# Half a head as the unit of the second attention layer, with VectorE maxima over two PSUM banks

## The edit

The unit of work becomes half a head: 1024 queries, 8 query tiles, 32 maxima products, 26 score tiles and 13 value chunks of 256 columns. One VectorE reduction covers two neighbouring banks (2 x 402 columns) and frees both; the product of the second bank alone signals. Maxima, the turned maxima, the transfers into the query stack and `finish` are done per half head, each with half of bank 7. The probability buffers are half as wide and twice as many. The stack of a coming head is loaded in two parts, at the start of either half. Lags are counted anew: `LEAD` is 32 + 12 products of maxima (before (32 + 6) x 2), and at most one value chunk follows each score tile.

```diff
-NE = 2 * NT
-NX = NB * KT
+UNITS = 2 * NH
+UT = NT // 2
+UW = T // 2
+UB = UW // BLK
+NM = 4 * UT
+NX = UB * KT
 STACKS = 3
-PBS = 4
+PBS = 8
 SBANKS = 3
 MBANK = 3
-LEAD = NE + 6
-PV_LAG = 4
+MBANKS = 4
+LEAD = NM + 12
+PV_LAG = 3
+FIRST_LAG = 6
+FINISH_LAG = 6
...
-        PB = [k.sb(f"probs{i}", [P, T]) for i in range(PBS)]
-        mx = k.sb("row_max4", [P, NT, 4])
+        PB = [k.sb(f"probs{i}", [P, UW]) for i in range(PBS)]
+        mx = k.sb("row_max2", [P, UT, 2])
         mneg = k.sb("row_max_neg", [P, 32], F32R)
         mturn = [k.sb(f"row_max_turned{i}", [P, 32]) for i in range(2)]
-        OT = [k.sb(f"out_turned{i}", [P, NT, 32]) for i in range(2)]
-        rec = [k.sb(f"recip{i}", [P, NT, 1]) for i in range(2)]
+        OT = [k.sb(f"out_turned{i}", [P, UT, 32]) for i in range(2)]
+        rec = [k.sb(f"recip{i}", [P, UT, 1]) for i in range(2)]
...
-                put_max(0)
-                for h in range(1, NH):
-                    put_max(h)
-                    if h + STACKS - 1 < NH:
-                        sp.wait_ge(exp_ready, NX * h)
-                        load_stack(h + STACKS - 1)
-                        for i in range(CLEARS):
-                            clear.dma(sp, done)
-                            done += 1
+                for u in range(UNITS):
+                    put_max(u)
+                    h, half = divmod(u, 2)
+                    if h >= 1 and h + STACKS - 1 < NH:
+                        if half == 0:
+                            sp.wait_ge(exp_ready, 2 * NX * h)
+                        load_stack(h + STACKS - 1, 0 if half else UP)
+                        if half:
+                            for i in range(CLEARS):
+                                clear.dma(sp, done)
+                                done += 1
...
-                def row_max(m, half):
-                    h, e = divmod(m, NE)
-                    t, part = divmod(e, 2)
-                    if half == 0:
-                        if e == 0:
-                            pe.wait_ge(stack_loaded[h % STACKS], 192 * (h // STACKS + 1))
-                    piece = 2 * m + half
-                    if piece >= 4:
-                        pe.wait_ge(mx_used, piece - 3)
-                    keys = KEYS_OF[2 * part + half]
-                    pe.matmul(bank[MBANK + piece % 4][:, 0:KW], QS[h % STACKS][UP:UP + ROW_M, t * P:(t + 1) * P],
-                                   KS[h % STACKS][UP:UP + ROW_M, keys:keys + KW], start=True, stop=True).then_inc(mx_ready, 1)
+                def row_max(m):
+                    u, e = divmod(m, NM)
+                    h, half = divmod(u, 2)
+                    t, part = divmod(e, 4)
+                    t += half * UT
+                    if e == 0 and half == 0:
+                        pe.wait_ge(stack_loaded[h % STACKS], 192 * (h // STACKS + 1))
+                    if m >= MBANKS and m % 2 == 0:
+                        pe.wait_ge(mx_used, (m - MBANKS) // 2 + 1)
+                    keys = KEYS_OF[part]
+                    mm = pe.matmul(bank[MBANK + m % MBANKS][:, 0:KW], QS[h % STACKS][UP:UP + ROW_M, t * P:(t + 1) * P],
+                              KS[h % STACKS][UP:UP + ROW_M, keys:keys + KW], start=True, stop=True)
+                    if m % 2:
+                        mm.then_inc(mx_ready, 1)
 
                 def scores(x):
-                    h, i = divmod(x, NX)
-                    c, qb = divmod(i, NB)
+                    u, i = divmod(x, NX)
+                    h, half = divmod(u, 2)
+                    c, b = divmod(i, UB)
                     if i == 0:
-                        pe.wait_ge(mrow_loaded[h % 2], 64 * (h // 2 + 1))
+                        pe.wait_ge(mrow_loaded[u % 2], 64 * (u // 2 + 1))
                     if x >= SBANKS:
                         pe.wait_ge(exp_ready, x - SBANKS + 1)
                     n = ROW_M + 1
+                    tok = half * UW + b * BLK
                     pe.matmul(bank[x % SBANKS][:], KS[h % STACKS][0:n, c * P:(c + 1) * P],
-                              QS[h % STACKS][0:n, qb * BLK:(qb + 1) * BLK], start=True, stop=True).then_inc(score_ready, 1)
+                              QS[h % STACKS][0:n, tok:tok + BLK], start=True, stop=True).then_inc(score_ready, 1)
 
                 def values(user):
-                    h, c = divmod(user, KT)
+                    u, c = divmod(user, KT)
                     if c == 0:
-                        pe.wait_ge(vh_ready, h + 1)
-                        if h:
-                            pe.wait_ge(ot_ready, h)
-                    pe.wait_ge(exp_ready, NB * user + NB)
+                        pe.wait_ge(vh_ready, u // 2 + 1)
+                        if u:
+                            pe.wait_ge(ot_ready, u)
+                    pe.wait_ge(exp_ready, UB * user + UB)
                     probs = PB[user % PBS][:].rearrange("p (t q) -> p t q", q=P)
+                    cols = slice((u % 2) * UW // 4, (u % 2 + 1) * UW // 4)
                     for g in range(4):
-                        last = pe.matmul(bank[7][32 * g:32 * g + 32, :], VH[h % 3][:, c, :],
+                        last = pe.matmul(bank[7][32 * g:32 * g + 32, cols], VH[u // 2 % 3][:, c, :],
                                          probs[:, :, 32 * g:32 * g + 32], start=c == 0, stop=c == KT - 1)
                     last.then_inc(pv_done, 1)
 
                 for m in range(LEAD):
-                    for half in range(2):
-                        row_max(m, half)
-                x = 0
+                    row_max(m)
+                m = LEAD
                 chunks = 0
-                for m in range(LEAD, NE * NH + LEAD):
-                    until = min((m - LEAD + 1) * NX // NE, NX * NH)
-                    for half in range(2):
-                        if m < NE * NH:
-                            row_max(m, half)
-                        if x < until:
-                            scores(x)
-                            x += 1
-                    while x < until:
-                        scores(x)
-                        x += 1
-                    while chunks < KT * NH and NB * chunks + NB + PV_LAG * (2 if chunks % KT == 0 else 1) <= x:
+                for x in range(NX * UNITS):
+                    scores(x)
+                    until = min(LEAD + (x + 1) * NM // NX, NM * UNITS)
+                    while m < until:
+                        row_max(m)
+                        m += 1
+                    if chunks < KT * UNITS and UB * chunks + UB + PV_LAG + (0 if chunks % KT else FIRST_LAG) <= x + 1:
                         values(chunks)
                         chunks += 1
-                while chunks < KT * NH:
+                while chunks < KT * UNITS:
                     values(chunks)
                     chunks += 1
 
             @block.scalar
             def _(s):
-                for x in range(NX * NH):
-                    user, qb = divmod(x, NB)
-                    if qb == 0 and user >= PBS:
+                for x in range(NX * UNITS):
+                    user, b = divmod(x, UB)
+                    if b == 0 and user >= PBS:
                         s.wait_ge(pv_done, user - PBS + 1)
                     s.wait_ge(score_ready, x + 1)
-                    s.activation(PB[user % PBS][:, qb * BLK:(qb + 1) * BLK], bank[x % SBANKS][:], ACT.Exp,
+                    s.activation(PB[user % PBS][:, b * BLK:(b + 1) * BLK], bank[x % SBANKS][:], ACT.Exp,
                                  scale=1 / HD ** 0.5).then_inc(exp_ready, 1)
 
             @block.vector
             def _(v):
-                def finish(h):
-                    v.wait_ge(pv_done, KT * (h + 1))
-                    if h >= 2:
-                        v.wait_ge(on_ready, h - 1)
-                    v.transpose(OT[h % 2][:].rearrange("p t d -> p (t d)"), bank[7][:]).then_inc(ot_ready, 1)
-                    v.wait_ge(ot_ready, h + 1)
-                    v.reciprocal(rec[h % 2][:], OT[h % 2][:, :, HD:VW]).then_inc(rec_ready, 1)
+                def finish(u):
+                    v.wait_ge(pv_done, KT * (u + 1))
+                    if u >= 2:
+                        v.wait_ge(on_ready, u - 1)
+                    cols = slice((u % 2) * UW // 4, (u % 2 + 1) * UW // 4)
+                    v.transpose(OT[u % 2][:].rearrange("p t d -> p (t d)"), bank[7][:, cols]).then_inc(ot_ready, 1)
+                    v.wait_ge(ot_ready, u + 1)
+                    v.reciprocal(rec[u % 2][:], OT[u % 2][:, :, HD:VW]).then_inc(rec_ready, 1)
 
...
-                for m in range(NE * NH):
-                    h, e = divmod(m, NE)
-                    for half in range(2):
-                        piece = 2 * m + half
-                        v.wait_ge(mx_ready, piece + 1)
-                        v.tensor_reduce(mx[:, e // 2, 2 * (e % 2) + half:2 * (e % 2) + half + 1], bank[MBANK + piece % 4][:, 0:KW],
-                                        AX_X, ALU.max).then_inc(mx_used, 1)
-                    if e == NE - 1:
```

(74 more changed lines are left out.)

## The program it belongs to

```python
scores = jnp.einsum('bhqd,bhkd->bhqk', Q, K) * scale
attn = jax.nn.softmax(scores, axis=-1)
out = jnp.einsum('bhqk,bhkd->bhqd', attn, V)
out = out.transpose(0, 2, 1, 3).reshape(B, Sq, NUM_HEADS * HEAD_DIM)
return out @ Wo.T + bo
```

## The kernel as it stood

| | before |
|---|---|
| time, median of 3 runs | 1880.64 us (1875.71 to 1897.78) |
| the profiled execution | 1898.52 us, its span 1896.9 us |
| busy over the span: TensorE, VectorE, ScalarE | 69%, 54%, 38% |
| window 400 to 500 us: TensorE, VectorE, ScalarE busy of 100 us | 96.14, 92.73, 75.92 us, granted clock 0.98 |
| window 600 to 700 us: the same | 95.64, 86.86, 71.07 us, granted clock 0.90 |
| VectorE waiting for the maxima's products, 400 to 900 us | 55.4 us in 76 waits |
| ScalarE waiting for scores, 400 to 900 us | 136.0 us in 175 waits |
| weight loads of the maxima's products waiting for VectorE, 400 to 900 us | 187.3 us in 356 waits |

### Its profile

The page is one execution under the profiler, slowest core; times in us unless marked ns, Lnnn a source line. Parts: engine busy times, 40 slices in busy tenths (PEclk is TensorE's granted clock), DMA queues, the critical chain, the costliest instruction groups (busy, mean ns, idle before and its releaser), DMA issues. The chain is left out here.

```text
span 1896.9 us, 25671 instructions
## 1 busy us (share of the span) xinstructions
PE 1304.1 (69%) x7519; PEld 846.1 (45%) x7520; DVE 1022.1 (54%) x2215; ACT 723.4 (38%) x1390; POOL 447.0 (24%) x434
## 2 busy tenths in 40 slices
PE   7759875999999999999963111276889989840000
PEld 3448753544444444444342011166888878740000
DVE  3452343999988888888157800033444454432424
ACT  1323322377777677767711000022444444420000
POOL 2202212000000000000011577602210131247673
PEclk9869986699999899989986565588999999975555
DMA  6010017524434533450010233204443354463332
GB/s 229 0 53 0 0 73 153 149 64 87 105 64 75 97 84 65 79 112 3 1 33 1 79 116 114 91 0 142 155 145 111 122 157 134 140 215 106 92 107 62
DMA packets 109982, 171.42 MB, mean 90 GB/s; under 512 B 20853, under 2 KB 84185, under 8 KB 108378
## 3 DMA queue, kind: packets, MB, share of 16 engines
q1 hardware_dynamic: 53078, 92.94, 20.1%
q10 hardware_dynamic: 44548, 44.06, 7.3%
q0 software_dynamic: 12288, 33.57, 5.6%
HBM read 89.50 MB, written 78.64 MB: 89 GB/s over the span
## 5 line engine op out<-in xcount | busy, mean ns | idle before, releaser
L989 DVE TENSOR_REDUCE row_max<-banks 128x1 f32<-128x402 f32 x1024 | 506.2, 567 | 74.1 <-PE banks L911 73.6
L968 ACT ACTIVATE probs<-banks 128x512 f32<-128x512 f32 x832 | 431.3, 605 | 207.0 <-PE banks L922 206.8
L911 PE MATMUL banks<-k_stack,q_stack 48*128 48x402 f32 x1024 | 339.6, 433 | 35.1 <-DMA k_stack<-keys_hi 20.7
L922 PE MATMUL banks<-q_stack,k_stack 49*128 49x512 f32 x832 | 322.9, 468 | 9.4 <-ACT probs L968 9.2
L911 PEld LDWEIGHTS banks<-k_stack,q_stack 48*128 48x128 f32 x1024 | 192.3, 202 | 268.5 <-DVE row_max L989 218.3
L934 PE MATMUL banks<-probs,v_head 128*32 128x512 f32 x1664 | 241.1, 663 | 0.0
L922 PEld LDWEIGHTS banks<-q_stack,k_stack 49*128 49x128 f32 x832 | 146.3, 193 | 41.8 <-ACT probs L968 38.0
L1019 POOL TENSOR_TENSOR xn<-out_turned,recip 128x256 f32<-128x256 f32 x16 | 9.9, 622 | 625.1 <-DVE recip L979 625.1
L1271 POOL DMA_INDIRECT slot_rows_d<-xn_row,idx x128 | 128.0, 1000 | 102.5 <-issue 102.5
L1662 POOL DMA_INDIRECT rows_y<-expert_rows_d,idx_y x128 | 133.0, 1039 | 66.6 <-issue 39.5
L1675 DVE SCALAR_TENSOR_TENSOR shared_out<-rows_y,weight_of,shared_out 128x256 f32 x128 | 61.9, 484 | 130.6 <-issue 80.6
(11 more groups left out here) (300 smaller groups left out, 2146.0 us busy)
## 6 DMA issues: line engine op xcount, KB each, us to landing
slot_rows_d<-zero_rows SPq DMA_DIRECT2D x50, 512.0 KB, 9.6
slot_rows<-slot_rows_d ACTq DMA_DIRECT2D x76, 256.0 KB, 2.8
expert_rows_d<-e_y ACTq DMA_DIRECT2D x74, 256.0 KB, 2.2
e_gu_raw<-in_w1gu SPq DMA_DIRECT2D x28, 352.0 KB
q_stack<-queries_hi SPq DMA_DIRECT2D x64, 128.0 KB, 5.8
k_stack<-keys_hi SPq DMA_DIRECT2D x64, 104.0 KB, 7.0
expert_rows_d<-zero_rows SPq DMA_DIRECT2D x25, 256.0 KB, 3.9
e_down_raw<-in_w1down SPq DMA_DIRECT2D x28, 176.0 KB
```

Source lines behind the costliest of these rows:

```text
L911: pe.matmul(bank[MBANK + piece % 4][:, 0:KW], QS[h % STACKS][UP:UP + ROW_M, t * P:(t + 1) * P], KS[h % STACKS][UP:UP + ROW_M, keys:keys + ...
L922: pe.matmul(bank[x % SBANKS][:], KS[h % STACKS][0:n, c * P:(c + 1) * P], QS[h % STACKS][0:n, qb * BLK:(qb + 1) * BLK], start=True, stop=Tr ...
L968: s.activation(PB[user % PBS][:, qb * BLK:(qb + 1) * BLK], bank[x % SBANKS][:], ACT.Exp, scale=1 / HD ** 0.5).then_inc(exp_ready, 1)
L989: v.tensor_reduce(mx[:, e // 2, 2 * (e % 2) + half:2 * (e % 2) + half + 1], bank[MBANK + piece % 4][:, 0:KW], AX_X, ALU.max).then_inc(mx_u ...
```

## On the chip

New time over old: 1.2228, so slower.

The changed kernel takes 2303.67 us (median of 10 runs, 2294.41 to 2314.18) against 1880.12 us before (10 runs, 1875.71 to 1897.78): a ratio of 1.2228, 95% interval 1.2184 to 1.2272. It is slower by 424 us. The profiled execution of after took 2311.11 us, its span is 2309.3 us.

What follows compares the result with a forecast made beforehand. VectorE's row maxima were taken to bound layer 2 attention; per head 2.4 - 0.7 + 1.8 = 3.5 us, 53 us over 15 heads, plus 13 us at the end, 66 us in all: 1815 us, range 1778 to 1860.

Steps and rivals of the forecast that it cites:

- the 3.15 us wait of VectorE: Layer 2 attention: once a head VectorE waits 3.15 us for TensorE doing two value chunks; forecast to shrink, 1.35 us left.
- the double run of 3.64 us: Layer 2 attention: TensorE does two value chunks in 3.64 us at clock 0.50 while VectorE waits; never together after the change.
- VectorE limits the attention before: Layer 2 attention: VectorE's row maxima, 64 a head at 0.49 us pitch, take 31.4 of a head's 37.53 us.
- A maximum over 804 columns takes 0.98 us at a pitch of 0.91: VectorE in attention: at 1.03 ns a column, 804 columns take 0.98 us, pitch near 0.91, so 29.0 us a head.
- 2.4 us of VectorE's time saved a head: Attention maxima: halving their number cuts VectorE's time from 31.4 to 29.0 us a head, 2.4 less.
- named as a risk: Attention: value chunks follow each other after one score each and banks return in pairs; 1.35 us of waiting left for it.
- Closing work twice, 0.7 us more a head: End of each half head: closing work comes twice, half as wide, costing about 0.7 us more a head.
- Less waiting, 1.8 us a head: Attention: VectorE's 3.15 us wait for TensorE shrinks to 1.35 us, a gain of 1.8 us a head.
- the strongest way to a slower kernel: Attention: paired banks stall TensorE at both closings, half clock twice a head; about 40 us a head, kernel 1905 us.
- 13 us gained at the end: End of attention: maxima's lead shrinks from 62 to 36 scores, so 26 fewer exponentials run alone at 0.506 us: 13 us.

## Afterwards

### Why the prediction was wrong

The main cause: in the changed kernel TensorE runs the whole attention at 1.2 GHz (granted clock 0.50 in every stretch of 100 us from 400 to 1300 us, in the kernel before 0.90 to 0.98 in those from 400 to 800 us), and becomes the limit. A head takes 62.4 us, before 37.5. The clock is not lost because TensorE has less to do. It is down when the attention starts, in both kernels. In the kernel before it is up behind the first value chunks: 512 columns wide, two of them in one run of 3.64 us. In the changed one value products come 1.08 us at a time, between scores and maxima, and it never comes up in the attention. Undoing the pairs of banks alone in the changed kernel left the clock at 0.50 (2276.5 us). Letting the chunks that are due follow each other, four in a run at the start of each half head, and nothing else, took the kernel from 2303.7 to 1988.5 us; two by two throughout, to 2042.0 us. With a run of four in the first half head alone the clock was 1.00 for some 16 us, fell at the first closing (where the value chunks of a half head have ended and VectorE turns their bank) and did not come back in the attention: 2284.1 us.

The step of the prediction that failed is the sentence on the 3.15 us wait of VectorE: that it "should shrink, since value chunks are of 256 columns and never come two together". In place of 1.8 us less waiting a head, all of VectorE's waits for these products grew from 4.6 to 29.8 us a head (74.1 and 476.3 us over 16 heads). The prediction took the double run of 3.64 us for a cost only. It is also what stands just before the clock rises, and the rows gave the hint: the clock was 0.50 in the run (the window 660 to 662 us) and the next chunk, at 663.51 us, took 1.06 us, a little over half of 1.82. All other terms were worked out at the full clock, which was taken as given. The double run itself turned out not to be needed in most heads: with the kernel before kept but never two chunks together, three single ones of 1.93 us brought the clock up at the start, and the kernel took 1898.9 us. Only in its last head, with nothing but scores between the chunks, did the clock stay at 0.50, and that head took 49.9 us, before 33.3.

Point by point:

- VectorE limits the attention before: right (92.73 of 100 us busy, only 53.17 after).
- A maximum over 804 columns takes 0.98 us at a pitch of 0.91: right, 0.991 us, and 1.90 us for two.
- Hence 2.4 us of VectorE's time saved a head: overstated. With the paired maxima alone in the kernel before the work of a head fell by 1.35 us and its waits for TensorE grew by 1.64 us, and the kernel took 1908.9 us, a ratio of 1.016. The likely reason, argued from the program and not shown, is that with two pairs in place of four single banks TensorE has one place in hand. This was named as a risk, but the sum held only 1.35 us of waiting for it and the value chunks together.
- Closing work twice, 0.7 us more a head: right. The four operations of VectorE that end a half head (two reduce and turn the row maxima, two turn the value bank and take reciprocals) take 1.02 us (0.17, 0.21, 0.44, 0.20), so 2.04 a head, before 1.39 (0.22, 0.21, 0.71, 0.25).
- Less waiting, 1.8 us a head: wrong even where the clock does come up. With runs of four the head takes 43.1 us on average, for the clock falls at each of two closings, and VectorE starves 3.4 to 4.2 us each time in the three looked at, before 3.15 once. The prediction said this, as the strongest way to a slower kernel, with 40 us a head and 1905 us. The mechanism was the one seen in that kernel (1988.5 us) and it was under-priced; of the changed kernel itself it missed that nothing brings the clock up again. What a loss costs shows in the kernel before: a head behind whose closing the clock held took 34.86 us, one where it fell for longest 37.5.
- 13 us gained at the end: right in kind, but hidden by the half clock. From the reduction that closes the last maxima to the last turned value bank it is 42.2 us before and 39.8 in the changed kernel; with the runs of four in each half head, where the clock comes up, it is 24.3.

The Trainium skill, on its page "TensorE: Matmul & The Clock Gate", section "What's actually happening", puts it this way: "the default state is throttled, and activity releases the throttle." This case's traces agree as far as the start goes, with 0.50 at the start of the attention in both kernels and 1.00 behind the first value chunks of one of them. Busy time as the profile lists it does not release the clock by itself, though: the changed kernel lists 97.9 of 100 us on TensorE and stays at 0.50. The section "A second HAM failure mode: psum-queue depth-cycling" of the same page of the Trainium skill tells of a kernel whose short idle times between groups of products make the clock swing to and fro. The kernel with runs of four does swing, 0.50 to 1.00 in each half head, with idle times of 0.17 to 0.73 us before it falls; whether these do it, or the pause of the value chunks at the same place, no run shows. The changed kernel stays at 0.50.

What is not settled: what the chip counts as enough work. TensorE's busy share does not tell the two apart, since the changed kernel shows 97.9% at a clock of 0.50 and the kernel before 96% at 0.98. Nor does the width of the chunks alone: single ones of 1.93 us brought the clock up in most heads and not in the last. It was not tried either whether the changed kernel would keep the full clock if its values did not pause at the closings.

### What to carry to other kernels

Before the busy work of an engine whose clock is granted is cut finer, find in the trace where the clock rises and which instructions stand just before that; a long dense run that looks like a hiccup for its neighbours may be what brings the clock up, and splitting it may cost more than all that the finer order gains. The same stretch of a schedule can run at either clock, so judge a new one from the state in which it starts and from what brings the clock back after a fall, not from the steady state of the old one. And where four places freed one by one become two freed in pairs, count the waits at the hand-over against the fixed cost saved: here 1.64 us against 1.35 us in a head.

### What the runs showed of the hardware

- The same order of instructions on TensorE ran at a clock of 1.00 for about 16 us and then at 0.50 for the rest of the attention (the changed kernel with a run of four value chunks in the first half head only). Which one it gets depended on what went before. A chunk of 256 columns takes 0.64 us in the one and 1.08 us in the other.
- The clock rose behind pieces with breaks, in the kernel before with its double run of value chunks split: after three value chunks of 512 columns, 1.93 us each at half clock, with scores and maxima products for about 1 us between them. It did not behind eleven such chunks with only scores for 0.7 to 2.7 us between them, in the last head of the same kernel, nor behind chunks of 256 columns, 1.08 us each with 0.7 to 1.2 us between them within a half head, in the whole attention.
- It fell in a stretch that is not idle: TensorE was busy 1.23 of 2 us in the window before the fall and 1.41 in that of the fall, with single waits of at most 0.6 us (the changed kernel with the one run of four).
- It does not fall at every such place: in the kernel before two of fifteen closings passed at 1.00, one of them with TensorE busy 1.30 of 2 us (400 to 402 us). The heads behind these two took 34.86 us, those behind the others 36.5 to 37.7, the last two aside.
